# Row maxima of the second layer from pairs of half-height products, with one VectorE reduction over two PSUM banks

## What was changed

The second layer has its own order of steps, with three pairs of maximum products for each group in place of six products. Each pair is two products of 64 rows of contraction: one in rows 0 to 63 of the array, with the high part of the keys in KS1, and one in rows 64 to 127, with a copy of that part in KB1. They write the two banks of one tensor, and one VectorE instruction reduces both. The earlier product contracted 128 rows, the high and the low part of the keys. To hold the copy in the upper rows, KB1 and QB1 are turned over, and the second score product contracts 128 rows instead of 96, with 32 rows of zeros among them. Four pairs run ahead of the first group, in place of seven products.

```diff
-LEAD = (6, 7)
+LEAD = (6, 4)
+PAIRS_OF_MAXIMA = 3
-        mxb = [ctx.enter_context(nc.psum_tensor(f"mxb{r}", [128, 512], fp32)) for r in range(MAX_RING)]
+        mxb = ctx.enter_context(nc.psum_tensor("mxb", [128, MAX_RING, 512], fp32))
...
+        def steps1():
+            seq, ahead = [], iter(range(LEAD[1], PAIRS_OF_MAXIMA * G))
...
+            for g in range(G):
+                first = NU * g
+                seq.append(("R", g))
+                if g > 0:
+                    seq.append(("V", first - 1))
+                seq.append(("S", first))
+                m()
+                seq.append(("S", first + 1))
+                seq.append(("S", first + 2))
+                m()
+                seq.append(("V", first))
+                if g > 0:
+                    seq.append(("T", g - 1))
+                if 0 < g < G - 1:
+                    seq.append(("X", g - 1))
+                seq.append(("V", first + 1))
+                if g == G - 1:
+                    seq.append(("X", g - 1))
+                m()
             return seq + [("V", NU * G - 1)]
...
-            put("KB1_pad", KB1[0:64, NK:NK_PAD], 0.0)
-            put("KB1", KB1[64:128].bitcast(fp32), WORD_OF_ONES)
+            put("KB1_pad", KB1[64:128, NK:NK_PAD], 0.0)
+            put("KB1", KB1[0:64].bitcast(fp32), WORD_OF_ONES)
+            put("QB1", QB1[32:64].rearrange("p g n -> p (g n)").bitcast(fp32), 0.0)
...
+            def pair_taken(t):
+
+                g, k = divmod(t, PAIRS_OF_MAXIMA)
+                v.wait_ge(A1["max_scores"], t + 1)
+                nc.vector.tensor_reduce(mxc[:, 1, g].rearrange("p m c -> p (m c)")[:, 2 * k:2 * k + 2], mxb[0:MQ, :, 0:CH], AX.X, ALU.max)\
+                    .then_inc(A1["max_taken"], 1)
...
-            for i in range(6):
+            for i in range(PAIRS_OF_MAXIMA):
                 block_of_maxima(A1, 1, i)
             low_queries(0)
             low_queries(1)
-            block_of_maxima(A1, 1, 6)
+            block_of_maxima(A1, 1, PAIRS_OF_MAXIMA)
...
-                for dst in (KS1, KB1[0:64]):
+                for dst, rows_of in ((KS1, src), (KB1[64:128], src[0:64])):
...
+            def pair_of_max_scores(A_, L, t):
+
+                g, k = divmod(t, PAIRS_OF_MAXIMA)
+                if t > 0:
+                    pe.wait_ge(A1["max_taken"], t)
+                if k == 0:
                     pe.wait_ge(E["q1_hi"], g + 1)
...
+                for r, keys in enumerate((KS1, KB1)):
+                    lo = r * DK1
+                    m, c = divmod(2 * k + r, NCH)
+                    last = mm(mxb[0:MQ, r, 0:CH], QS1[lo:lo + DK1, g, m * MQ:m * MQ + MQ], keys[lo:lo + DK1, c * CH:c * CH + CH],
+                              pos=(lo, 0))
+                last.then_inc(A1["max_scores"], 1)
...
-                        last = mm(dst, KB1[0:96, keys], QB1[0:96, g, :], start=False)
+                        last = mm(dst, KB1[:, keys], QB1[:, g, :], start=False)
...
             queries1(0)
             queries1(1)
             pe.wait_ge(E["tr_evac"], 2 * NCH)
-            max_scores(A1, 1, 0)
-            max_scores(A1, 1, 1)
+            pair_of_max_scores(A1, 1, 0)
 
             pe.wait_ge(E["wscale"], 1)
             queries1(2)
-            max_scores(A1, 1, 2)
+            pair_of_max_scores(A1, 1, 1)
             queries1(3)
-            max_scores(A1, 1, 3)
             feed(0)
-            max_scores(A1, 1, 4)
+            pair_of_max_scores(A1, 1, 2)
             feed(1)
-            max_scores(A1, 1, 5)
             feed(2)
             done(feed(3), "ff_proj")
             pe.wait_ge(fill, filled["xqT"])
-            max_scores(A1, 1, 6)
+            pe.wait_ge(fill, filled["QB1"])
+            pair_of_max_scores(A1, 1, 3)
             attend(A1, 1)
```

More of the change, by code:

```diff
@@ L74, in build @@
         sc = [ctx.enter_context(nc.psum_tensor(f"sc{r}", [128, 2, 512], fp32)) for r in range(SC_RING)]
-        mxb = [ctx.enter_context(nc.psum_tensor(f"mxb{r}", [128, 512], fp32)) for r in range(MAX_RING)]
+        mxb = ctx.enter_context(nc.psum_tensor("mxb", [128, MAX_RING, 512], fp32))
         acc = ctx.enter_context(nc.psum_tensor("acc", [128, 512], fp32))
         misc = ctx.enter_context(nc.psum_tensor("misc", [128, 512], fp32))
-        bank = [sc[0][:, 0, :], sc[0][:, 1, :], sc[1][:, 0, :], sc[1][:, 1, :], mxb[0][:], mxb[1][:], acc[:], misc[:]]
+        bank = [sc[0][:, 0, :], sc[0][:, 1, :], sc[1][:, 0, :], sc[1][:, 1, :], mxb[:, 0, :], mxb[:, 1, :], acc[:], misc[:]]
         cols = sb("cols", [128, NCOL])
@@ L191, in spread_out, with steps0 @@
             return (misc if g < G - 1 else acc)[:, GQ:2 * GQ]
-        def steps(L):
-            seq, ahead = [], iter(range(LEAD[L], 6 * G))
+        def steps0():
+            seq, ahead = [], iter(range(LEAD[0], 6 * G))
             def m(n=1):
@@ L203, in steps @@
                 first = NU * g
-                def before(kind, here):
-                    if g > 0 and here:
-                        seq.append((kind, g - 1))
                 seq.append(("R", g))
@@ L213, in steps @@
                 else:
-                    m(2 - L)
+                    m(2)
                 seq.append(("S", first))
@@ L217, in steps, with m @@
                 seq.append(("S", first + 1))
-                before("T", L == 0)
+                if g > 0:
+                    seq.append(("T", g - 1))
                 m()
                 seq.append(("S", first + 2))
-                before("X", L == 0)
-                m(2 if (L, g) == (0, 0) else 1)
+                if g > 0:
+                    seq.append(("X", g - 1))
+                m(2 if g == 0 else 1)
                 seq.append(("V", first))
-                before("T", L == 1)
                 m()
-                before("X", L == 1 and g < G - 1)
                 seq.append(("V", first + 1))
-                before("X", L == 1 and g == G - 1)
-                m(1 if (L, g) == (0, 0) else 2)
+                m(1 if g == 0 else 2)
+            return seq + [("V", NU * G - 1)]
+        def steps1():
+            seq, ahead = [], iter(range(LEAD[1], PAIRS_OF_MAXIMA * G))
+            def m():
+                seq.extend([("M", i) for _, i in zip(range(1), ahead)])
+            for g in range(G):
+                first = NU * g
+                seq.append(("R", g))
+                if g > 0:
+                    seq.append(("V", first - 1))
[5 more added lines that the diff above has]
+                seq.append(("V", first))
+                if g > 0:
+                    seq.append(("T", g - 1))
+                if 0 < g < G - 1:
+                    seq.append(("X", g - 1))
+                seq.append(("V", first + 1))
+                if g == G - 1:
+                    seq.append(("X", g - 1))
+                m()
             return seq + [("V", NU * G - 1)]
@@ L457, in taken @@
                 v.wait_ge(A_["max_scores"], i + 1)
-                nc.vector.tensor_reduce(mxc[:, L, g, m, c:c + 1], mxb[i % MAX_RING][0:MQ, 0:CH], AX.X, ALU.max)\
+                nc.vector.tensor_reduce(mxc[:, L, g, m, c:c + 1], mxb[0:MQ, i % MAX_RING, 0:CH], AX.X, ALU.max)\
                     .then_inc(A_["max_taken"], 1)
+            def pair_taken(t):
[3 more added lines that the diff above has]
+                    .then_inc(A1["max_taken"], 1)
             def maxima(A_, L, g):
-                v.wait_ge(A_["max_taken"], 6 * (g + 1))
+                v.wait_ge(A_["max_taken"], (6, PAIRS_OF_MAXIMA)[L] * (g + 1))
                 nc.vector.tensor_reduce(MB[:, L, g, :, 0], mxc[:, L, g], AX.X, ALU.max).then_inc(A_["max_block"], 1)
@@ L490, in block_of_maxima @@
             def block_of_maxima(A_, L, i):
-                taken(A_, L, i)
-                if i % 6 == 5:
-                    maxima(A_, L, i // 6)
+                if L == 1:
+                    pair_taken(i)
+                    if i % PAIRS_OF_MAXIMA == PAIRS_OF_MAXIMA - 1:
+                        maxima(A_, L, i // PAIRS_OF_MAXIMA)
+                else:
+                    taken(A_, L, i)
+                    if i % 6 == 5:
+                        maxima(A_, L, i // 6)
             def attend(A_, L, beside={}):
-                for kind, i in steps(L):
+                for kind, i in (steps0, steps1)[L]():
                     if kind == "X" and (L, i) == (1, G - 2):
@@ L652, in low_queries @@
                 v.wait_ge(E["q1_hi"], g + 1)
-                done(nc.vector.tensor_tensor(QB1[0:64, g, :], bank[g][0:64, 0:GQ], QS1[0:64, g, :], ALU.subtract), "q1_lo")
-            for i in range(6):
+                done(nc.vector.tensor_tensor(QB1[64:128, g, :], bank[g][64:128, 0:GQ], QS1[64:128, g, :], ALU.subtract), "q1_lo")
+            for i in range(PAIRS_OF_MAXIMA):
                 block_of_maxima(A1, 1, i)
@@ L711, in attend @@
             def attend(A_, L, scale, first):
-                spare = (96, 64)[L]
-                dst = (QS0[96:128].rearrange("p g j n -> p g (j n)"), QB1[64:96])[L]
+                spare = (96, 0)[L]
```

(20 more changed lines are left out.)

## The program it belongs to

```python
x = x + tanh(g_xattn[0]) * L0_xattn(layernorm(x), ctx, ctx, ...)   # 16 heads of 8
x = x + tanh(g_ffn[0]) * L0_ffn(layernorm(x), ...)                 # 8 experts, the best two
x = x + tanh(g_xattn[1]) * L1_xattn(layernorm(x), ctx, ...)        # here
x = x + tanh(g_ffn[1]) * L1_ffn(layernorm(x), ...)                 # quantised, with a convolution

# L1_xattn
q = (xn @ Wq).reshape(b, n, 16, 64).transpose(0, 2, 1, 3) * 64 ** -0.5
k, v = split(cn @ Wkv)                                             # 64 features each
attn = softmax(einsum('bhid,bjd->bhij', q, k))
out = (attn @ v) @ Wo + (silu(gate) * h) @ Wff2
```

## The kernel as it stood

| what | before |
|---|---|
| median of three runs | 120.42 us |
| span of the profiled execution, slowest core | 120.1 us |
| spans of the eight cores | 115.9 to 120.1 us |
| TensorE products, busy | 103.7 us (86%) |
| VectorE, busy | 77.5 us (65%) |
| ScalarE, busy | 44.1 us (37%) |
| GpSimd, busy | 47.7 us (40%) |
| 48 reductions of maxima on VectorE (both layers) | 31.3 us, 675 ns each |
| 24 maximum products of the second layer | 9.0 us, 395 ns each |

### Its profile

The page is one execution under the profiler, slowest core; times in us unless marked ns, Lnnn a source line. Parts: engine busy times, 40 slices in busy tenths (PEclk is TensorE's granted clock), DMA queues, the critical chain, the costliest instruction groups (busy, mean ns, idle before and its releaser), DMA issues.

```text
span 120.1 us, 2551 instructions; the slowest of 8 cores (115.9 to 120.1 us)
## 1 busy us (share of the span) xinstructions
PE 103.7 (86%) x1000; PEld 65.0 (54%) x1000; DVE 77.5 (65%) x210; ACT 44.1 (37%) x87; POOL 47.7 (40%) x66
## 2 busy tenths in 40 slices
PE   6589999999988993899979799999999999699501
PEld 2142875576757691327423666657577677563300
DVE  2734697969786378591536289896877635577171
ACT  4032488483837100405900325728046271000100
POOL 4978820004032920402001962338769565931000
PEclk9995999999999999769999999999999999999996
DMA  2896166333999998899990000000000000000000
GB/s 33 162 204 159 25 151 154 78 101 94 191 222 217 298 345 280 235 267 294 209 163 4 8 0 0 0 5 0 0 0 0 5 0 0 3 5 0 0 0 10
DMA packets 10019, 11.78 MB, mean 98 GB/s; under 512 B 822, under 2 KB 6926, under 8 KB 10007
## 3 DMA queue, kind: packets, MB, share of 16 engines
q1 hardware_dynamic: 10007, 11.61, 39.4%
HBM read 10.43 MB, written 0.03 MB: 87 GB/s over the span
## 4 chain that ended last, share of the span: by engine, by line
PE 46%; DMA 17%; SPq 17%; DVE 10%; issue 4%; ACT 3%; POOL 1%; DVEq 0%; POOLq 0%
PE sc L835 22%; SPq L236 17%; DMA w<-in_L_ffn_w 13%; PE acc L835 9%; PE misc L835 8%; PE mxb L835 5%; DMA xT<-in_ctxT 4%; DVE w L480 1%; POOL lnw L313 1%; ACT P L735 1%; DVE w L486 1%; DVE summed L488 1%; ACT khi L746 1%; DVE mxc L458 1%; DVE ysel L636 1%
## 5 line engine op out<-in xcount | busy, mean ns | idle before, releaser
L458 DVE TENSOR_REDUCE mxc<-mxb 112x1 f32<-112x500 f32 x48 | 31.3, 675 | 10.3 <-PE mxb L835 9.7
L735 ACT ACTIVATE P<-sc 125x896 f32<-125x896 f32 x24 | 21.2, 916 | 3.4 <-PE sc L835 2.8
L835 PE MATMUL sc<-QS,KS 128*128 128x224 bf16 x96 | 16.6, 260 | 0.7 <-ACT P L735 0.5
L835 PE MATMUL acc<-P,KV 125*64 125x224 f32 x96 | 11.7, 365 | 0.0
L835 PEld LDWEIGHTS sc<-QS,KS 128*128 128x128 bf16 x96 | 8.9, 98 | 4.3 <-ACT P L735 1.0
L835 PE MATMUL sc<-idle 128*128 128x512 bf16 x36 | 10.1, 435 | 1.2 <-DVE idle L516 1.2
L835 PE MATMUL sc<-QB,KB 96*128 96x224 bf16 x48 | 10.1, 260 | 0.0
L835 PE MATMUL mxb<-khi,QN 128*112 128x500 bf16 x24 | 9.5, 409 | 0.4 <-DVE mxc L458 0.2
L480 DVE TENSOR_TENSOR w<-P 125x448 f32<-125x448 f32 x12 | 8.0, 675 | 2.4 <-ACT P L735 2.3
L351 POOL TENSOR_TENSOR OM<-ON,cols 128x224 f32<-128x224 f32 x3 | 1.7, 559 | 19.6 <-DVE ON L471 19.6
L835 PE MATMUL mxb<-KS,QS 128*112 128x500 bf16 x24 | 9.0, 395 | 0.1
(11 more groups left out here) (233 smaller groups left out, 187.4 us busy)
## 6 DMA issues: line engine op xcount, KB each, us to landing
w<-in_L_ffn_w SPq DMA_DIRECT2D x2, 1024.0 KB
wo<-in_L_xattn_Wo SPq DMA_DIRECT2D x2, 512.0 KB, 10.1
convw<-in_convw SPq DMA_DIRECT2D x1, 768.0 KB, 9.2
xT<-in_ctxT SPq DMA_DIRECT2D x3, 250.0 KB, 5.3
KS<-khi SPq DMA_DIRECT2D x8, 93.8 KB, 2.2
ctxN<-in_ctx SPq DMA_DIRECT2D x1, 750.0 KB
wq<-in_L_xattn_Wq SPq DMA_DIRECT2D x1, 512.0 KB, 8.0
wff<-in_L_xattn_Wff SPq DMA_DIRECT2D x1, 512.0 KB, 7.1
```

Of the source, the lines that this page charges most:

```text
L458: nc.vector.tensor_reduce(mxc[:, L, g, m, c:c + 1], mxb[i % MAX_RING][0:MQ, 0:CH], AX.X, ALU.max)\
L735: nc.scalar.activation(P[:, n % P_RING].rearrange("p (a k) n -> p a (k n)", a=2), sc[n % SC_RING][0:KT, :, 0:2 * GQ], ACT.Exp, scale=scale ...
L835: return nc.tensor.matmul(dst, lhsT, rhs, start=start, stop=stop, skip_group_check=True, tile_position=pos)
```

## Measured

New time over old: 1.028, so slower.

The changed kernel takes 123.25 us (123.05 to 123.42) against 120.2 us for the kernel before on the same chip: 1.028 times the time, 95% interval 1.0236 to 1.0324. Times are medians of all runs of a kernel, while ratios leave out runs in which the cores of one die took longer at a lower granted clock, or which lay over 1.5% above the kernel's fastest. The profiled execution took 123.25 us; its slowest core, 5, has a span of 121.5 us.

What follows compares the result with a forecast made beforehand. The prediction took TensorE to bound the kernel from 73 to 93 us, with VectorE beside it. It summed -1.9 us for products, +1.6 for waits and +0.3 ahead of the first group to about nothing: 120.5 us, range 119.2 to 122.0.

Steps and rivals of the forecast that it cites:

- Products: In the TensorE-bound stretch, 8 pairs replace 16 products, a pair costing about one product: the chain loses some 1.9 us.
- Waits at the spreads: In the steps of groups 1 and 2, TensorE idles about 0.9 us, twice, less 0.2 us: 1.6 us given back.
- Ahead of the first group: Before the first group, both banks are held for a whole reduction, TensorE and VectorE taking turns: 0.3 us lost.
- The strongest way to a slower kernel: Halves do not overlap: each pair about 0.2 us more in eight places and the lead, waits stay; 122.9 us.
- One instruction for two banks: On VectorE, one reduction over 1,000 columns should take about 1.15 us, 0.2 us less than two.

## Afterwards

### Why the prediction was wrong

The main cause: in the changed order the maxima of two banks come due at one place, so that VectorE has 1.2 us of reductions in one piece where it had 0.68, and TensorE cannot go on until that piece and VectorE's work behind it are done, ahead of the first group and at the spreads of groups 0 and 1. With each reduction cut to half its columns, and all else kept, the kernel took 119.21 us instead of 123.25, and the stage from the first maximum product to the turning of the tokens 42.5 us instead of 45.7 to 47.1 (43.2 before). It is the piece and its place, not the single instruction: with full-height products handed over one by one, a reduction for each, and the changed order kept, TensorE still stood 1.76 and 0.96 us at the two spreads (on a core whose clock stayed up), and the kernel took 123.97 us. Of the 3.9 us by which this stage grew on most cores, 1.2 lie ahead of the second score step, 1.35 in the groups, and 1.4 go with a fall of TensorE's granted clock.

Point by point:

- The sum was -1.9 us for products, +1.6 for waits at the spreads, +0.3 ahead of the first group, and no more: 120.5 us. Measured: about -1.0, +2.4, +1.2, and +1.4 for the clock, which had no term.
- Products: a pair was to cost what one product did. The halves do overlap, starting in the same 0.01 us. But between score products a pair adds as much to the chain as two full-height products: 2.36 us against 2.39 for a stretch with two pairs. The Trainium skill, page "TensorEngine Tiling (Array Packing)", section "Tiling Modes", says that a change of tiling mode drains TensorE; the trace agrees, as far as one gap shows it: the pair starts 0.19 us behind the last score product, while a full-height pair in the same place, with the same waits, starts 0.09 us behind it. The gain of 1.0 us is a remainder, not measured by itself: the waits grew by 2.4 us and the groups by only 1.35.
- Waits at the spreads: the mechanism was right, and the size was off. The forecast was 0.9 us idle, twice. It was 1.44 and 1.04 us, and what stood there before was 0.1 us in all, not the 0.2 that was taken off. The first is longer because the addition of weight tiles took 1.23 us instead of 0.62, beside a GpSimd multiplication of 2.87 us for two. The Trainium skill, page "SBUF — State Buffer", section "Summary: rules for kernel authors", says that a VectorE instruction with two SBUF inputs and a GpSimd one that reads SBUF keep each other out until the first is done. The trace agrees: with two reductions in place of the one, the addition came at another moment and took 0.62 us, and the two multiplications 3.07.
- Ahead of the first group: that TensorE and VectorE would take turns was seen, but it was given 0.3 us. That price came from a row of three reductions of the kernel before; it left out that the second score step waits for query parts that VectorE computes behind the reduction of the fourth pair. From the first maximum product to the second score step it took 8.0 us instead of 6.8. With full-height products handed over bank by bank, it took 7.7 us where the joint hand-over took 8.6.
- The clock was not in the forecast. On seven of eight cores it fell to 1.2 GHz for about 3 us behind the 1.44 us standstill, and these cores needed 47.0 to 47.1 us where the one without a fall needed 45.7. With products of zeros in the standstill it stayed up there on all eight cores; on two it then fell ahead of the first group, and the four runs took 122.03 to 124.42 us. So the fall at the spread went away with the standstill, but the standstill alone does not decide: with full-height products TensorE stood 1.38 us at the same place and no core's clock fell in the stage. What filling it is worth in time is open.
- The strongest way to a slower kernel was given as halves that do not overlap, ending at 122.9 us. That the time came close to it is luck: the halves do overlap.
- One instruction for two banks was to take 1.15 us and save 0.2 us against two. It took 1.20 and saves 0.06: two reductions behind each other took 1.26 us, not twice 0.68.

That the spread stood too early was our first reading of the wait. With the spread issued a value step later, 2.3 of the 2.5 us of waiting came back, most of it at the next block of maxima, and the kernel took 122.76 us. So it is VectorE's work there that is too long for the interval; moving one step to a later place only moved the wait.

### What to carry to other kernels

Where two pieces of work of one engine come due at one place, they are one long piece for the engine that waits, whether one instruction does them or two: compare that piece with what the other engine has to do meanwhile. Where two engines hand a ring of two banks back and forth, joining both banks into one hand-over takes away the overlap of filling and draining, here about 1 us over four pairs: price it as product plus whole reduction, in turns, and follow everything that the draining engine does behind it up to the next thing the other one needs. Two products in two halves of the array saved 0.2 us behind value products and in hand-overs and nothing between score products, so read the chain at each place before counting on an overlap. Adding an idle stretch to TensorE may cost more than its length, so look at the granted clock of every core, not the slowest one alone.

### What the runs showed of the hardware that was not expected

Two VectorE reductions of 500 columns behind each other took 1.26 us where a single one took 0.68, and one of 1,000 columns 1.20. Half-height products that ran together cost the chain as much as two full-height ones between score products (2.36 against 2.39 us for the same stretch). The granted clock fell behind a standstill of 1.44 us on seven cores of eight; with full-height products and a standstill of about the same size (1.38 us, 2.5 us for both spreads) it fell on none in this stage, but with full-height products handed over bank by bank, and a standstill of 1.76 us, on five. What decides it is left open.
